# An attention and feed-forward kernel: the prologue in half pieces, clears moved, V and pair 1's projections placed between the first maxima

**Trace summary.** How to read it: one execution, slowest core, us unless ns; L and a number is a source line. 1 busy time by engine, 2 the same in 40 slices (tenths; PEclk the granted TensorE clock), 3 DMA queues, 4 the chain that set the end, 5 groups by cost and what they waited for, 6 DMA issues and landing times.

```text
span 1569.1 us, 24096 instructions
## 1 busy us (share of the span) xinstructions
PE 1480.6 (94%) x8576; PEld 1263.2 (81%) x8576; DVE 888.5 (57%) x1816; ACT 1012.2 (65%) x1919; POOL 1028.0 (66%) x976
## 2 busy tenths in 40 slices
PE   4899999999989999999999999999999999999746
PEld 3678888878878888888888888888888888888546
DVE  6655555555545565656556565555656556564246
ACT  3577676767666676766667676666767666676332
POOL 1466666666666675877667585776758576677664
PEclk9899999999999999999999999999999999999869
DMA  3132213221332121221232122231232112221000
GB/s 120 48 115 62 89 52 97 55 83 48 122 115 82 54 89 48 68 82 55 82 108 89 48 56 67 55 109 55 89 91 72 64 54 81 55 62 48 28 1 27
DMA packets 60855, 110.88 MB, mean 71 GB/s; under 512 B 16064, under 2 KB 40896, under 8 KB 60736
## 3 DMA queue, kind: packets, MB, share of 16 engines
q1 hardware_dynamic: 60736, 109.35, 23.2%
HBM read 61.34 MB, written 13.89 MB: 48 GB/s over the span
## 4 chain that ended last, share of the span: by engine, by line
PE 82%; POOL 8%; DVE 7%; issue 2%; ACT 1%; ACTq 0%; POOLq 0%; DVEq 0%
PE bank L646 22%; PE bank L621 15%; PE bank L520 11%; PE bank L593 8%; PE bank L580 7%; PE bank L544 6%; PE bank L692 5%; POOL probs_lo L1107 3%; PE bank L704 3%; PE bank L629 2%; PE bank L600 2%; DVE max_part L937 1%; POOL h_lo L1149 1%; DVE tanh_h L997 1%; DVE tanh_h L994 1%
## 5 line engine op out<-in xcount | busy, mean ns | idle before, releaser
L1107 POOL TENSOR_TENSOR probs_lo<-probs,probs_hi 128x512 fp32r<-128x512 f32 x576 | 738.9, 1289 | 452.9 <-ACT probs_hi L802 452.7
L937 DVE TENSOR_REDUCE max_part<-bank 128x1 f32<-128x512 f32 (+2 forms) x640 | 361.3, 581 | 367.8 <-PE bank L600 236.6
L799 ACT ACTIVATE probs<-bank 128x512 f32<-128x512 f32 x576 | 344.4, 598 | 288.2 <-PE bank L629 194.2
L621 PE MATMUL bank<-Q,K 128*128 128x512 f32 (+3 forms) x1536 | 384.5, 352 | 6.2 <-issue 6.2
L802 ACT ACTIVATE probs_hi<-bank 128x512 fp32r<-128x512 f32 x576 | 342.2, 594 | 0.0
L621 PEld LDWEIGHTS bank<-Q,K 128*128 128x128 f32 x1536 | 253.3, 190 | 34.7 <-issue 7.0
L646 PE MATMUL bank<-probs_hi,VH 128*128 128x512 f32 (+3 forms) x768 | 256.3, 374 | 7.7 <-POOL probs_lo L1107 7.3
L593 PE MATMUL bank<-K,Q 128*128 128x512 f32 (+3 forms) x768 | 248.5, 365 | 4.5 <-DVE max_part L937 2.9
L646 PE MATMUL bank<-probs_hi,VL 128*128 128x512 f32 (+3 forms) x768 | 234.7, 346 | 0.0
L646 PE MATMUL bank<-probs_lo,VH 128*128 128x512 f32 (+3 forms) x768 | 234.4, 346 | 0.0
L593 PEld LDWEIGHTS bank<-K,Q 128*128 128x128 f32 x768 | 136.2, 190 | 33.4 <-DVE max_part L937 8.4
(11 more groups left out here) (135 smaller groups left out, 2342.0 us busy)
## 6 DMA issues: line engine op xcount, KB each, us to landing
Q<-Q SPq DMA_DIRECT2D x64, 256.0 KB, 3.5
K<-K SPq DMA_DIRECT2D x64, 256.0 KB, 3.4
recip_bc<-recip_scratch SPq DMA_DIRECT2D x64, 256.0 KB, 3.4
wh<-w_scratch SPq DMA_DIRECT2D x12, 768.0 KB, 4.3
wl<-w_scratch SPq DMA_DIRECT2D x12, 768.0 KB, 5.9
wo_quad<-wo SPq DMA_DIRECT2D x16, 256.0 KB, 2.9
y<-x SPq DMA_DIRECT2D x4, 1024.0 KB, 5.5
x_tail<-x SPq DMA_DIRECT2D x13, 256.0 KB, 3.0
```

The costliest lines, as they stand in the source:

```text
L621: last = mm(bk[:, at:at + cols], KX[:, n, P * i:P * i + P], QX[:, n, q0:q0 + cols], start=(KX is K1 and at == 0), stop=(KX is K2 and k not ...
L799: A(pe_[:, g % 2, :], stb[g % 2][:, :], ACT.Exp).then_inc(exp_done, 1)
L937: last = V.reduce_max(mp[:, j, c:c + 1], bk[:, at:at + cols], AX.X)
L1107: G.tensor_tensor(pl[:, g % RING, :], pe_[:, g % 2, :], ph[:, g % RING, :].bitcast(F32), ALU.subtract).then_inc(lo_done, 1)
```

**Timings so far.**

| | before |
|---|---|
| median of 3 runs | 1571.89 us (1570.89 to 1572.41) |
| the profiled execution | 1570.93 us |
| its span in the profile | 1569.1 us |
| mean granted TensorE clock | 0.979 of full speed |
| TensorE matmul busy | 1480.6 us (94%) |
| VectorE, ScalarE, GpSimd busy | 888.5 (57%), 1012.2 (65%), 1028.0 us (66%) |
| TensorE's share of the chain that ended last | 82% |

**Task.**

```python
def attn(x, Wq, Wk, Wv, Wo, gamma, beta):          # x 4 x 1024 x 256, 16 heads of 64
    q, k, v = (jnp.einsum('bsd,hde->bhse', x, W) for W in (Wq, Wk, Wv))
    scores = jnp.einsum('bhse,bhte->bhst', q, k)
    scores = jnp.where(causal, scores / jnp.sqrt(64.0), -jnp.inf)
    out = jnp.einsum('bhst,bhte->bhse', jax.nn.softmax(scores, axis=-1), v)
    y = x + out.transpose(0, 2, 1, 3).reshape(B, S, H * E) @ Wo
    return layernorm(y, eps=1e-3) * gamma + beta

def ffn(x, w_gate, w_up, w_down):                   # int32 weights / 127, hidden 768
    return (silu(x @ wg.T) * (x @ wu.T)) @ wd.T

x = layernorm(x + attn(x, ...), eps=1e-5)
x = layernorm(x + ffn(x, ...), eps=1e-5)
```

**Modification.** The prologue loads w in four pieces of 384 columns instead of two of 768, in the order x0, x1, w0, w1, x2, x3, w2, w3. VectorE clears only pair 0's rows of `Q2` and `K2` ahead of `xl`; the masks and pair 0's ones rows come after it, pair 1's rows are cleared in step 5 and get their ones in step 7. The constant columns of `VH` and `VL` are filled by GpSimd behind `wl`. TensorE no longer waits for all constants at its start; each wait stands where a buffer is first used. In the first iteration the V units move from steps -15, -15, -14, -14 to steps -12, -10, -8, -6, and pair 1's projections from steps -1, 1, 2, 3 to steps -5 to -2.

```diff
 
-P1_AT = [-1, 1, 2, 3]
+P1_AT, P1_AT_FIRST = [-1, 1, 2, 3], [-5, -4, -3, -2]
 WO_AT, WO_AT_LAST, WO_AT_END = [11, 13, 15, 21], [11, 13, 15, 16], [9, 10, 11, 12]
 P0_AT = [17, 18, 19, 20]
-V_AT, V_AT_FIRST = [32, 34, NST + 4, NST + 6], [21, 21, 22, 22]
+V_AT, V_AT_FIRST = [32, 34, NST + 4, NST + 6], [24, 26, 28, 30]
 LOAD_RAW_AT, RAW_HI_AT, RAW_LO_AT = [3, 4, 9, 10], [7, 8, 10, 12], [8, 9, 11, 13]
...
             it, s = divmod(g - P1_AT[u], NST)
-            return it if s == 0 and 0 <= it < NIT else None
+            if g == P1_AT_FIRST[u]:
+                return 0
+            return it if s == 0 and 1 <= it < NIT else None
 
...
                 sp.wait_ge(proj_hi, 2 * proj_unit(it, pair, 3) + 2)
-                if it == 0:
-                    sp.wait_ge(buf_init, 1)
                 sp.dma_start(bits(K2[0:E, a, :]), bits(K1[0:E, a, :])).then_inc(k_dup[pair], 16)
                 sp.dma_start(bits(K2[E:P, b, :]), bits(K1[E:P, b, :])).then_inc(k_dup[pair], 16)
 
             def max_to_row(h):
                 n = h % QH
                 sp.wait_ge(mx_read, mx_event_t(h) + 1)
+                if h < QH:
+                    sp.wait_ge(buf_init, 2 * (h // 2) + 1)
                 row = E if n % 2 == 0 else 0
...
 
-            for j, src in enumerate([x_piece(0, 0), x_piece(0, 1), wqkv[0:1, 0, :, :].rearrange("o p n -> (o p) n"),
-                                     wqkv[0:1, 1, :, :].rearrange("o p n -> (o p) n"), x_piece(0, 2), x_piece(0, 3)]):
-                if j in (2, 3):
-                    dst = y[:, 3 * (j - 2):3 * (j - 2) + 3, :].rearrange("p t d -> p (t d)")
-                else:
-                    p = j if j < 2 else j - 2
-                    dst = HT[:, p % KD, CH * (p // KD):CH * (p // KD) + CH]
-                sp.dma_start(dst, src).then_inc(pro_loaded[j], 16)
+            for p in range(4):
+                if p % 2 == 0:
+                    for q in (p, p + 1):
+                        sp.dma_start(HT[:, q % KD, CH * (q // KD):CH * (q // KD) + CH], x_piece(0, q)).then_inc(x_loaded[q], 16)
+                    for q in (p, p + 1):
+                        sp.dma_start(first_w(q), w_piece(0, q)).then_inc(w_loaded0[q], 16)
             sp.dma_start(gm[:, :], gamma.partition_broadcast(P).rearrange("e o n -> e (o n)")).then_inc(consts_loaded, 16)
             sp.dma_start(bt[:, :], beta.partition_broadcast(P).rearrange("e o n -> e (o n)")).then_inc(consts_loaded, 16)
-            sp.wait_ge(pro_wlo, KD)
+            sp.wait_ge(pro_wlo, 4)
             store_w(0)
...
                     pe.wait_ge(pro_xlo, 2 * u + 2)
-                    pe.wait_ge(pro_wlo, KD)
+                    pe.wait_ge(pro_wlo, 2)
+                if it == 0 and pair == 1 and u == 0:
+                    pe.wait_ge(pro_wlo, 4)
                 c, kind = u % 2, u // 2
...
                 if it == 0:
+                    pe.wait_ge(pro_wlo, 4)
                     pe.wait_ge(proj_lo, 2 * proj_unit(0, 0, 3) + 2)
...
                     pe.wait_ge(mx_read, e - 1)
+                if e == 0:
+                    pe.wait_ge(const_b, 1)
                 if k == 0 and n % 2 == 0:
...
                     pe.wait_ge(hi_done, g - 1)
+                if h < QH and k == 0:
+                    pe.wait_ge(buf_init, 2 * (h // 2) + 2)
                 if k == 0:
...
                     pe.wait_ge(ht_copied, 2 * h - 1 + k)
+                if g == 0:
+                    pe.wait_ge(v_init, 1)
                 pe.wait_ge(lo_done, g + 1)
...
 
-            pe.wait_ge(const_b, 5)
-            pe.wait_ge(buf_init, 1)
             for g in range(FIRST, END):
...
                     act.wait_ge(pv_mm, NST * it - NS + V_LAST[u])
-                else:
-                    act.wait_ge(buf_init, 1)
                 for t, i in enumerate(V_TILES[u]):
...
             def stage_x(p):
-                act.wait_ge(pro_loaded[p if p < 2 else p + 2], 16)
+                act.wait_ge(x_loaded[p], 16)
                 cols = slice(CH * (p // KD), CH * (p // KD) + CH)
                 A(xh[:, p % KD, cols], HT[:, p % KD, cols], ACT.Copy).then_inc(pro_xhi, 1)
 
-            def stage_w(k):
-                act.wait_ge(pro_loaded[2 + k], 16)
-                A(wh[:, k, :], y[:, 3 * k:3 * k + 3, :].rearrange("p t d -> p (t d)"), ACT.Copy).then_inc(pro_whi, 1)
-
-            stage_x(0)
-            stage_x(1)
-            stage_w(0)
-            stage_w(1)
-            stage_x(2)
-            stage_x(3)
+            def stage_w(p):
+                act.wait_ge(w_loaded0[p], 16)
+                A(wh[:, p % KD, WH * (p // KD):WH * (p // KD) + WH], first_w(p), ACT.Copy).then_inc(pro_whi, 1)
+
+            for p in (0, 2):
+                stage_x(p)
+                stage_x(p + 1)
+                stage_w(p)
+                stage_w(p + 1)
             for g in range(FIRST, END):
...
             V = nc.vector
+
+            def zero_rows(pair):
+
+                for X in (Q2, K2):
+                    V.memset(X[E:P, 2 * pair, :].bitcast(F32), 0.0)
+                    last = V.memset(X[0:E, 2 * pair + 1, :].bitcast(F32), 0.0)
+                last.then_inc(buf_init, 1)
+
+            def ones_rows(pair):
+
+                dve.wait_ge(buf_init, 2 * pair + 1)
+                V.memset(K2[E:E + 1, 2 * pair, :].bitcast(F32), 1.0)
+                V.memset(K2[0:1, 2 * pair + 1, :].bitcast(F32), 1.0).then_inc(buf_init, 1)
 
...
                     recip(h)
+                if g == 5:
+                    zero_rows(1)
+                if g == 7:
+                    ones_rows(1)
                 for n, gset, ts, at in tails(g):
...
 
-            for pair in range(2):
-                a, b = 2 * pair, 2 * pair + 1
-                for X in (Q2, K2):
-                    V.memset(X[E:P, a, :].bitcast(F32), 0.0)
-                    last = V.memset(X[0:E, b, :].bitcast(F32), 0.0)
-            last.then_inc(const_b, 1)
-            dve.wait_ge(const_b, 1)
-            for pair in range(2):
-                V.memset(K2[E:E + 1, 2 * pair, :].bitcast(F32), 1.0)
-                V.memset(K2[0:1, 2 * pair + 1, :].bitcast(F32), 1.0)
             V.memset(mp[:, :, :], LOWEST)
-            V.memset(VH[:, :, :, E:2 * E].bitcast(F32), 1.0)
-            last = V.memset(VL[:, :, :, E:2 * E].bitcast(F32), 0.0)
-            last.then_inc(buf_init, 1)
+            zero_rows(0)
+            for p in range(4):
+                dve.wait_ge(pro_xhi, p + 1)
+                cols = slice(CH * (p // KD), CH * (p // KD) + CH)
+                V.tensor_tensor(xl[:, p % KD, cols], HT[:, p % KD, cols], xh[:, p % KD, cols].bitcast(F32), ALU.subtract).then_inc(pro_xlo, 1)
             dve.wait_ge(const_step, 9)
             for a in range(2):
                 V.tensor_copy(maskT[:, a, :], mraw[:, 0:P])
                 V.tensor_copy(maskS[:, a, :], mraw[:, P:2 * P])
-            V.tensor_copy(identb[:, :], identf[:, :]).then_inc(const_b, 4)
-            for p in range(4):
-                dve.wait_ge(pro_xhi, p + 1)
-                cols = slice(CH * (p // KD), CH * (p // KD) + CH)
-                V.tensor_tensor(xl[:, p % KD, cols], HT[:, p % KD, cols], xh[:, p % KD, cols].bitcast(F32), ALU.subtract).then_inc(pro_xlo, 1)
+            V.tensor_copy(identb[:, :], identf[:, :]).then_inc(const_b, 1)
+            ones_rows(0)
             for g in range(FIRST, END):
...
                             pattern=[[-1, P]], channel_multiplier=1).then_inc(const_step, 1)
-            for k in range(KD):
-                pool.wait_ge(pro_whi, k + 1)
-                G.tensor_tensor(wl[:, k, :], y[:, 3 * k:3 * k + 3, :].rearrange("p t d -> p (t d)"), wh[:, k, :].bitcast(F32),
-                                ALU.subtract).then_inc(pro_wlo, 1)
+            pool.wait_ge(const_step, 9)
+            for p in range(4):
+                pool.wait_ge(pro_whi, p + 1)
+                cols = slice(WH * (p // KD), WH * (p // KD) + WH)
+                G.tensor_tensor(wl[:, p % KD, cols], first_w(p), wh[:, p % KD, cols].bitcast(F32), ALU.subtract).then_inc(pro_wlo, 1)
+            G.memset(VH[:, :, :, E:2 * E].bitcast(F32), 1.0)
+            G.memset(VL[:, :, :, E:2 * E].bitcast(F32), 0.0).then_inc(v_init, 1)
             for g in range(FIRST, END):
```

More of the change, by code:

```diff
@@ L189, in rows_of @@
             return y_tail[XTRA % 2 if g == EXTRA else n % 2][:, :, :]
-        pro_loaded = [sem(f"prologue_loaded{j}") for j in range(6)]
+        x_loaded, w_loaded0 = [sem(f"x_loaded{j}") for j in range(4)], [sem(f"w_loaded_first{j}") for j in range(4)]
         raw_loaded = [sem("raw_loaded0"), sem("raw_loaded1")]
@@ L200, in build @@
         out_stored, consts_loaded = sem("out_stored"), sem("consts_loaded")
-        const_step, const_b, buf_init = sem("const_step"), sem("const_bf16"), sem("buffers_initialised")
+        const_step, const_b, buf_init = sem("const_step"), sem("const_bf16"), sem("rows_initialised")
+        v_init = sem("v_constants")
```

(2 more changed lines are left out.)

**Forecast.** TensorE was taken to bound the steady state and VectorE the prologue, so time saved before the first scores carries through. Terms -10.2 + 0.7 - 1.5 - 4.0 + 3.5 = -11.5 gave 1560.4 us, range 1556 to 1565.5.

**Outcome.** New time over old: 0.9951, so close to no change.

The changed kernel takes 1563.44 us (median of 6 runs, 1562.23 to 1565.58) against 1571.39 us before (6 runs, 1570.37 to 1572.41): 7.95 us less, ratio 0.9951 with a 95% interval of 0.9939 to 0.9964. The profiled execution took 1562.23 us with a span of 1560.2 us, 9.0 us less than the span before. TensorE's matmul busy time is unchanged (1479.8 us against 1480.6), so what changed is waiting.

What follows compares the result with a forecast made beforehand.

Steps and rivals of the forecast that it cites:

- TensorE starts 10.2 us earlier: Prologue: with fewer clears ahead of the x remainders, w decides and TensorE starts near 8.8 instead of 18.97 us: minus 10.2.
- The way from there to the first maximum costs 0.7 us more: Prologue: other rows and constants on VectorE delay the first projection's remainder, the w store may delay duplicated Q: plus 0.7.
- First maxima to first scores 1.5 us shorter: First iteration: V and all four projections lie between them; the 22.8 us become about 21: minus 1.5.
- Pair 1's projections leave the first score steps, minus 4.0 us: First score steps: three projections leave, 1.36 us each on a busy TensorE: minus 4.0.
- The late fills give back 3.5 us: Step 5: four clears hold VectorE some 4.5 us; TensorE waits about 3, plus 0.5 for ones rows and late maxima.
- The slow case: Lower clock through V, pair 1 and first scores (12 us), six late fills stalling fully (7): about 1575 us; slower given 0.02.

**Why the prediction was right in direction and range, and where its sum was off.**

The forecast was 1560.4 us, range 1556 to 1565.5, faster; measured were 1563.44 against 1571.39 us. The gain was put at 11.5 us and was 7.95 (9.0 in the profiled executions). The main cause of the outcome is that V and pair 1's projections run between the first maxima: the kernel before with this alone takes 1564.67 against 1571.02 us, and the whole change without it takes 1572.90. TensorE used to wait between the first maxima and worked at a lower clock there (granted 0.68 in 40 to 50 us); now it has work there and the clock is 1.00. The faster prologue is real (TensorE starts 10.3 us earlier), but by two new losses on VectorE and the lower clock behind both it adds only 1.6 us to what the places bring.

- **TensorE starts 10.2 us earlier: right.** It started at 8.63 instead of 18.97 us, 10.3 us earlier, released by GpSimd's second half piece of w.
- **The way from there to the first maximum costs 0.7 us more: the step that failed.** It was put on the constants that VectorE still makes behind the x remainders and on the store of w, and did not reckon with GpSimd working beside VectorE. Before, 10.83 us lay between TensorE's start and the end of pair 0's projections (18.97 to 29.80); after, 15.31 us (8.63 to 23.94), 4.5 us more. The five casts of the masks and the identity, 0.7 us before, span 4.1 us, since they were moved to where GpSimd subtracts and fills; they last until GpSimd's second fill ends. TensorE then waits 3.40 us for VectorE, and behind that wait the granted clock is 0.50 (18 to 20 us). With the casts ahead of the x remainders they take 0.7 us again, start to first maximum takes 11.35 us, 0.5 more than before, the clock stays full to 20 us, and the kernel takes 1558.91 us. So the 0.7 was about the right size for all but the casts and the clock behind them.
- **First maxima to first scores 1.5 us shorter: too little.** From TensorE's first work behind pair 0 to the first scores, 22.57 us became 18.74, minus 3.8. The estimate counted about 18 us of VectorE's work and added much for TensorE's lower clock, but the granted clock was full from 30 us on, where TensorE was busy in 9.6 of the first 10 us. One projection of six matmuls took 2.56 us at 50 us before, at the lower clock, and 1.38 us now.
- **Pair 1's projections leave the first score steps, minus 4.0 us: nearly right.** The lead grew by 4.8 us from the first scores (9.7 us ahead) to step 5 (14.5 us ahead). The kernel before with the new places alone kept its lead of 8.1 us through steps 8 to 13, so GpSimd's work there gives nothing back.
- **The late fills give back 3.5 us: the mechanism right, the clock behind it left out.** VectorE's four clears in step 5 (4.7 us with the gaps) stand in front of the negated maxima of head 1, whose bank TensorE needs two steps later: it waited 3.0 us as forecast, but the lead fell by 4.8 us from step 5 to step 9. The rest goes with TensorE's clock behind the wait: TensorE was busy in 3.95 of the 4 us from 57 on, at a granted clock of 0.62. With the casts moved ahead the same wait of 2.99 us came with a clock of 1.00 behind it, and the lead fell by 3.3 us, ones rows included: there the 3.5 was the right size. The prediction named the lower clock only in its slow case and had no term for it behind a new wait. Without the fills on VectorE the lead does not fall (15.0 us at both steps), and the kernel takes 1558.58 us. With V and pair 1's projections back in their old steps the same fills cost 6.1 us, at a granted clock of 0.50 behind the wait, and ate the whole lead of 5.8.
- **What was not in the sum.** 0.9 us came back in steps 9 to 13. 1.5 us were lost in steps 24 to 36, in which TensorE waits for the row of maxima of head 3, issued behind a load of 1 MB: 2.6 us before, 2.7 after, and after this wait the granted clock fell (0.61 in 100 to 103 us) where before it did not (1.00 in 110 to 113 us). All six kernels with the change or a part of it waited 2.7 to 3.4 us there, had a granted clock of 0.57 to 0.66 in the 4 us behind, and lost 1.4 to 2.0 us, the one without the new prologue too, so this isn't an effect of one part; why the kernel before escapes it was not tried. One more microsecond lies between the profiled gain and that of the medians, inside the scatter of the runs.
- **The slow case.** Its sum doesn't come out as said: 12 and 7 us lost against 10.2 won at the start give 1580.7 us, and 1575.9 only with the other gains counted too. Nothing near it came.

By profile, from the kernel before (negative is ahead): -10.3 + 4.5 - 3.8 - 4.8 + 4.8 - 0.9 + 1.5 = -9.0 us.

VectorE's delay beside GpSimd fits what the Trainium skill, SBUF — State Buffer, section "SBUF: two separate sides", describes: a port pair that both share is an exclusive lock and not a split of bandwidth, taken by GpSimd's operations and by VectorE's in a 2-port mode or, against a GpSimd operation that reads SBUF, with two SBUF inputs, and the loser is blocked for the whole instruction. The trace agrees that it blocks: the second cast, begun at 10.51 us, ends with GpSimd's last fill (13.33 us and 13.25), and the two fills had not begun when it did, so here the delay outlasted the one GpSimd instruction that was running. It agrees, too, that maxima read from PSUM beside GpSimd's fills kept their 0.69 us.

**What to carry to other kernels.**

Work that a prologue sheds must go where its engine has slack in one piece: four clears of 0.91 us in one step overran two banks' worth of slack, made TensorE wait 3.0 us and cost 3.3 us at the full clock and 4.8 at the lower one, while the lead stayed whole where an idle GpSimd did them. When small SBUF-to-SBUF operations of VectorE are moved, look at what GpSimd does at the new place: 0.7 us of casts became 4.1. Fill the idle time of a matrix engine between dependent maxima before shortening what precedes them; alone this was worth 6.4 of the whole change's 8.0 us. And read the granted clock behind each new wait: the wait is not the whole price.

**What the runs showed of the hardware.**

A VectorE cast from 128x128 float32 to bf16 between SBUF tiles took 0.15 to 0.21 us alone and up to 2.82 us beside GpSimd's subtractions and fills; a pair of 128x512 subtractions with both inputs in SBUF took 1.28 us alone and 2.72 us beside them. A clear of one row of 1024 columns took VectorE as long as one of 64 rows (0.91 us), and a fill of 64 rows on GpSimd about the same (1.96 us for two). A wait of TensorE can be followed by a lower granted clock or not, and waits of one length fell on both sides: one of 2.99 us in the changed kernel was followed by 0.62 (57 to 61 us), one of 2.99 us with the casts first by 1.00 (54 to 58 us); one of 2.17 us ahead of the first maxima was followed by 0.50 in the changed kernel (24 to 26 us) and by 1.00 with the casts first and the fills on GpSimd (20 to 22 us). What decides between them no run here shows. At the lower clock a projection of six matmuls took 2.56 us, at the full one 1.36 to 1.38.
